# A shorter lead of the max blocks, value products in groups of four steps, and a reordered setup

**Profiler page.** How to read it: one execution, slowest core, us unless ns; L and a number is a source line. 1 busy time by engine, 2 the same in 40 slices (tenths; PEclk the granted TensorE clock), 3 DMA queues, 4 the chain that set the end, 5 groups by cost and what they waited for, 6 DMA issues and landing times.

```text
span 1103.7 us, 21120 instructions
## 1 busy us (share of the span) xinstructions
PE 1020.2 (92%) x7511; PEld 486.4 (44%) x7511; DVE 914.8 (83%) x2098; ACT 743.7 (67%) x1367; POOL 299.0 (27%) x351
## 2 busy tenths in 40 slices
PE   4999899999999999999999999999999899999990
PEld 3543233333433433333343343333235677777770
DVE  6898799899999999979999999999004878777773
ACT  6406687688788778758878877876555656666560
POOL 3301112231341341322134112012002454444441
PEclk9857899799999999969999999999557999999995
DMA  4535513212342332331233223021301577666736
GB/s 121 154 84 191 152 55 132 62 66 68 113 113 59 118 98 73 114 73 54 68 119 106 59 80 69 2 80 41 135 1 55 168 258 256 211 211 222 226 118 244
DMA packets 66599, 127.66 MB, mean 116 GB/s; under 512 B 16310, under 2 KB 40830, under 8 KB 60862
## 3 DMA queue, kind: packets, MB, share of 16 engines
q1 hardware_dynamic: 54222, 95.38, 28.7%
q0 software_dynamic: 10720, 29.70, 7.8%
q10 hardware_dynamic: 1552, 1.23, 0.3%
HBM read 72.30 MB, written 52.86 MB: 113 GB/s over the span
## 4 chain that ended last, share of the span: by engine, by line
PE 64%; DVE 22%; issue 5%; DMA 3%; ACT 2%; SPq 2%; POOL 1%; ACTq 0%; POOLq 0%; DVEq 0%
PE bank L668 23%; PE bank L681 21%; DVE blockmax L917 14%; PE bank L726 5%; PE bank L727 5%; PE bank L728 4%; PE bank L650 2%; DVE hid_l L1162 2%; DVE hid L1155 1%; SPq L547 1%; PE bank L698 1%; PE bank L739 1%; DMA x_in<-y_scratch 1%; ACT xs L237 1%; DMA k_st<-partk 1%
## 5 line engine op out<-in xcount | busy, mean ns | idle before, releaser
L825 ACT ACTIVATE probs<-bank 128x512 f32<-128x512 f32 x1024 | 560.3, 596 | 221.8 <-PE bank L668 178.6
L917 DVE TENSOR_REDUCE blockmax<-bank 128x1 f32<-128x512 f32 x1024 | 639.0, 682 | 38.7 <-PE bank L650 36.3
L650 PE MATMUL bank<-k_st,q_st 48*128 48x512 f32 x1024 | 423.0, 488 | 9.2 <-DVE blockmax L917 5.6
L668 PE MATMUL bank<-q_st,k_st 50*128 50x512 f32 x1024 | 402.7, 474 | 3.0 <-DMA q_st<-m_parts 3.0
L681 PE MATMUL bank<-probs,vh 128*17 128x256 f32 x4096 | 345.4, 412 | 15.0 <-ACT o_sb L833 14.9
L668 PEld LDWEIGHTS bank<-q_st,k_st 50*128 50x128 f32 x1024 | 163.1, 198 | 232.4 <-ACT probs L825 222.9
L650 PEld LDWEIGHTS bank<-k_st,q_st 48*128 48x128 f32 x1024 | 176.0, 196 | 53.2 <-DVE blockmax L917 48.0
L681 PEld LDWEIGHTS bank<-probs,vh 128*17 128x17 f32 x4096 | 69.2, 97 | 201.7 <-ACT probs L825 101.3
L1304 POOL DMA_INDIRECT y_scratch<-y_row,to_row x92 | 99.1, 1078 | 116.7 <-DVE y_row L1196 94.2
L863 ACT ACTIVATE hid<-bank,b_sb 128x512 f32<-128x512 f32 x92 | 63.3, 688 | 55.0 <-PE bank L728 31.6
L1294 POOL DMA_INDIRECT sorted_scratch<-x_row,slot_i x64 | 62.5, 976 | 132.2 <-DVE slot_i L1046 115.1
(11 more groups left out here) (177 smaller groups left out, 741.6 us busy)
## 6 DMA issues: line engine op xcount, KB each, us to landing
w_sb<-w_scratch SPq DMA_DIRECT2D x23, 1024.0 KB, 6.6
sorted_scratch<-blank SPq DMA_DIRECT2D x8, 2112.0 KB, 7.7
w_scratch<-w_hl POOLq DMA_DIRECT2D x24, 512.0 KB, 3.0
w_sb<-w_scratch SPq DMA_DIRECT2D x23, 512.0 KB, 3.7
w_raw<-in_L_ffn_W_dram POOLq DMA_DIRECT2D x24, 256.0 KB, 3.1
x_sb<-sorted_scratch SPq DMA_DIRECT2D x23, 264.0 KB, 3.6
parts_scratch<-partq SPq DMA_DIRECT2D x4, 1024.0 KB
parts_scratch<-partk SPq DMA_DIRECT2D x4, 1024.0 KB
```

The lines of the kernel that those rows point to most:

```text
L650: nc.tensor.matmul(ps_m[s % 3][:], q_st[rows, buf, q:q + P], k_st[rows, buf, 512 * j:512 * j + 512], start=True, stop=True, tile_position= ...
L668: nc.tensor.matmul(ps_s[s % 3][:], k_st[rows, buf, P * t:P * t + P], q_st[rows, buf, q:q + 512], start=True, stop=True, tile_position=(HAL ...
L825: nc.scalar.activation(probs[:, g % PROBS, j, :], ps_s[s % 3][:], ACT.Exp).then_inc(probs_done, 1)
L917: vec.tensor_reduce(blockmax[:, u % 2, c, j:j + 1], ps_m[s % 3][:], AX.X, ALU.max).then_inc(max_done, 1)
```

**Old kernel.**

- median of 3 runs: 1092.13 us (1086.56 to 1105.91)
- the profiled execution: time: 1105.91 us
- its span: 1103.7 us
- TensorE busy: 1020.2 us (92%)
- VectorE busy: 914.8 us (83%)
- ScalarE busy: 743.7 us (67%)
- max block reduce, line 917: 639.0 us, 682 ns each
- exponential, line 825: 560.3 us, 596 ns each
- the chain that ended last, by engine: PE 64%, DVE 22%, issue 5%, DMA 3%

**Reference program.**

```python
xn = layernorm(x)
q, k = (xn @ Wq + bq), (xn @ Wk + bk)          # 8 heads x 16
v = (xn @ Wv + bv)                             # 8 heads x 128
p = softmax(einsum('bhsd,bhtd->bhst', q, k) / sqrt(16))
att = einsum('bhst,bhtd->bhsd', p, v)
x = x + att.reshape(S, B, D, H).sum(-1).reshape(B, S, D)
xn = layernorm(x)
top_vals, top_idx = top_k(xn @ Wg + bg, 2)     # gate over 8 experts
h, g = xn @ W0[e] + b0[e], silu(xn @ W1[e] + b1[e])
x = x + sum over the two e of softmax(top_vals) * ((h * g) @ W2[e] + b2[e])
```

**Modification.**

`LEAD` goes from 64 to 52. A value product call covers four steps (two key tiles, eight products) in place of two steps, and the counts of `pv_done` follow. In the setup VectorE takes the shifts and the statistics ahead of the low part of q, and the statistics run one group less far ahead. The parts of q and k are stored in three pieces for each half of the batch, all from SyncE and all in the setup, where the second half was stored before after the first units; the stack of head 0 and the rows of ones are placed by SyncE too, where the keys and the ones were placed by GpSimd.

```diff
-LEAD = 64
+LEAD = 52
...
-DIRECT_SEM = 16 * 3
+DIRECT_SEM = 16 * 2 * 3
...
-def place_stack(queue, part, w, dst, h, landed):
+def place_stack(sp, part, q_st, k_st, h, landed):
...
-        sp.wait_ge(ql_done, GROUPS // 2)
-        place_stack(sp, part, 0, q_st, 0, stack_landed)
-        store_parts(sp, 0)
-        sp.wait_ge(parts_written[0], 16 * 4)
-        load_stack(sp, parts_d, q_st, k_st, 1, stack_landed)
+        sp.wait_ge(one_set, 1)
+        for h in range(STACKS):
+            for i in range(MROWS):
+                rows, buf = stack_rows(h, ROWS + i, 1)
+                sp.dma_start(k_st[rows, buf, :]..., one_rows[:]).then_inc(ones_landed, 16)
+        for b in range(BATCH):
+            heads = slice(HEADS * b, HEADS * b + HEADS)
+            for first, groups in ((0, 2), (2, 1), (3, 1)):
+                done = 4 * b + first + groups
+                cols = slice(512 * first, 512 * (first + groups))
+                if b == 0 and first == 3:
+                    sp.wait_ge(ql_done, done)
+                    sp.wait_ge(kl_done, done)
+                    place_stack(sp, part, q_st, k_st, 0, stack_landed)
+                for i, (sq, sk) in enumerate(((qh_done, kh_done), (ql_done, kl_done))):
+                    for w, part_done in ((0, sq), (1, sk)):
+                        sp.wait_ge(part_done, done)
+                        sp.dma_start(parts_d[w, heads, i, :, cols], part[w][i][:, b, cols].bitcast(F32)
+                                     ).then_inc(parts_written[b], 16)
+            if b == 0:
+                sp.wait_ge(parts_written[0], 16 * 4 * 3)
+                load_stack(sp, parts_d, q_st, k_st, 1, stack_landed)
...
-        pool.wait_ge(kl_done, GROUPS // 2)
-        place_stack(pool, part, 1, k_st, 0, [key_placed])
-        pool.wait_ge(one_set, 1)
-        pool.wait_ge(one_set, 1)
...
-                pool.dma_start(k_st[rows, buf, :]..., one_rows[:]).then_inc(ones_landed, 16)
...
-        for i in range(-4, GROUPS + 1):
+        for i in range(-3, GROUPS + 1):
+            in_groups(shifts, i + 2)
+            in_groups(statistics, i + 3)
             in_groups(query_low, i - 1)
-            in_groups(statistics, i + 4)
-            in_groups(moments, i + 4)
-            in_groups(variances, i + 4)
+            in_groups(moments, i + 3)
             in_groups(key_low, i - 1)
-            in_groups(shifts, i + 3)
+            in_groups(variances, i + 3)
...
-            if u == 1:
-                store_parts(sp, 1)
+            if u == 0:
+                sp.wait_ge(done["parts"][1], 16 * 4 * 3)
...
-        def value_products(k):
+        def value_products(g):
...
-            pe.wait_ge(probs_done, 2 * k + 2)
-            for c in range(4):
-                last = nc.tensor.matmul(ps_o[VW * c:VW * c + VC, 0:256], vh[..., t, :], probs[...])
+            pe.wait_ge(probs_done, 4 * g + 4)
+            for half in range(2):
+                t = 2 * (g % 8) + half
+                for c in range(4):
+                    last = nc.tensor.matmul(ps_o[VW * c:VW * c + VC, 0:256], vh[..., t, :], probs[...])
             last.then_inc(pv_done, 1)
...
-            if s >= 1 + LAG and (s - 1 - LAG) % 2 == 0 and (s - 1 - LAG) // 2 < STEPS // 2:
-                value_products((s - 1 - LAG) // 2)
+            if s >= 3 + LAG and (s - 3 - LAG) % 4 == 0 and (s - 3 - LAG) // 4 < STEPS // 4:
+                value_products((s - 3 - LAG) // 4)
...
             if j == 0 and g >= PROBS:
-                act.wait_ge(pv_done, 2 * (g - PROBS + 1))
+                act.wait_ge(pv_done, g - PROBS + 1)
```

More of the change, by code:

```diff
@@ L77, in load_stack @@
         sp.dma_start(dst[rows, buf, :].bitcast(F32), src).then_inc(landed[h % STACKS], 16)
-def place_stack(queue, part, w, dst, h, landed):
+def place_stack(sp, part, q_st, k_st, h, landed):
     b, heads = h // HEADS, slice(DK * (h % HEADS), DK * (h % HEADS) + DK)
-    for n, ij in enumerate(PRODUCTS):
+    for n, (i, j) in enumerate(PRODUCTS):
         rows, buf = stack_rows(h, DK * n, DK)
-        queue.dma_start(dst[rows, buf, :].bitcast(F32), part[w][ij[w]][heads, b, :].bitcast(F32)
-                        ).then_inc(landed[h % len(landed)], 16)
+        sp.dma_start(q_st[rows, buf, :].bitcast(F32), part[0][i][heads, b, :].bitcast(F32)
+                     ).then_inc(landed[h % STACKS], 16)
+        sp.dma_start(k_st[rows, buf, :].bitcast(F32), part[1][j][heads, b, :].bitcast(F32)
+                     ).then_inc(landed[h % STACKS], 16)
 def setup_programs(nc, ctx, io, parts_d, keep, stacks, vh, bank):
@@ L137, in setup_programs @@
     parts_written = [sem(f"parts_written{b}") for b in range(BATCH)]
-    ones_landed, key_placed = sem("ones_landed"), sem("key_placed")
+    ones_landed = sem("ones_landed")
     x_t = x.rearrange("b (n p) d -> p (b n) d", p=P)
@@ L147, in setup_sync @@
             sp.dma_start(xs[:, 4 * g:4 * g + 4, :], x_t[:, 4 * g:4 * g + 4, :]).then_inc(x_landed[g], 16)
-        sp.wait_ge(ql_done, GROUPS // 2)
-        place_stack(sp, part, 0, q_st, 0, stack_landed)
-        store_parts(sp, 0)
-        sp.wait_ge(parts_written[0], 16 * 4)
-        load_stack(sp, parts_d, q_st, k_st, 1, stack_landed)
[L155 to L161, removed]
+        sp.wait_ge(one_set, 1)
+        for h in range(STACKS):
+            for i in range(MROWS):
+                rows, buf = stack_rows(h, ROWS + i, 1)
+                sp.dma_start(k_st[rows, buf, :].bitcast(F32).rearrange("a (c s) -> a c s", s=P), one_rows[:]
+                             ).then_inc(ones_landed, 16)
+        for b in range(BATCH):
[15 more added lines that the diff above has]
+                load_stack(sp, parts_d, q_st, k_st, 1, stack_landed)
     def setup_gpsimd(pool):
@@ L397, in turn_biases @@
                             ).then_inc(b_cols, 1)
-    done = dict(xt=xt_done, q=ql_done, k=kl_done, v=v_done, b_all=ball_done, parts=parts_written, ones=ones_landed, key=key_placed)
-    return (setup_sync, setup_gpsimd, setup_scalar, setup_vector, setup_tensor), (turn_biases, store_parts), done
+    done = dict(xt=xt_done, q=ql_done, k=kl_done, v=v_done, b_all=ball_done, parts=parts_written, ones=ones_landed)
+    return (setup_sync, setup_gpsimd, setup_scalar, setup_vector, setup_tensor), turn_biases, done
 def main_stage(nc, ctx, io, weights, out, scratch, keep, stacks):
@@ L427, in main_stage @@
     with ExitStack() as first:
-        programs, (turn_biases, store_parts), done = setup_programs(nc, first, io, parts_d, keep, stacks, vh, bank)
+        programs, turn_biases, done = setup_programs(nc, first, io, parts_d, keep, stacks, vh, bank)
     setup_sync, setup_gpsimd, setup_scalar, setup_vector, setup_tensor = programs
@@ L530, in load_head @@
         def load_head(h):
-            if h == HEADS:
-                sp.wait_ge(done["parts"][1], 16 * 4)
             if h >= STACKS:
@@ L612, in _ @@
             load_block(b)
-        sp.wait_ge(pv_done, STEPS // 2)
+        sp.wait_ge(pv_done, STEPS // 4)
         for i in range(2):
@@ L641, in max_block @@
             if s == 0:
-                pe.wait_ge(done["key"], DIRECT_SEM)
                 pe.wait_ge(done["xt"], GROUPS)
@@ L669, in score_block @@
                              start=True, stop=True, tile_position=(HALF * (h % 2), 0)).then_inc(score_ps, 1)
-        def value_products(k):
-            u, t = k // KEYB, k % KEYB
-            h, g = u // 2, k // 2
-            if k == 0:
+        def value_products(g):
+            u, h = g // 8, g // 16
+            if g == 0:
                 pe.wait_ge(S["zero_done"], 2)
-            if t == 0 and u > 0:
+            if g % 8 == 0 and u > 0:
                 pe.wait_ge(o_done, u)
-            pe.wait_ge(probs_done, 2 * k + 2)
-            for c in range(4):
-                last = nc.tensor.matmul(ps_o[VW * c:VW * c + VC, 0:256], vh[:, h // HEADS, h % HEADS, t, :],
-                                        probs[:, g % PROBS, 2 * (k % 2) + c // 2, 256 * (c % 2):256 * (c % 2) + 256],
-                                        start=(t == 0), stop=(t == KEYB - 1), tile_position=(0, VW * c))
+            pe.wait_ge(probs_done, 4 * g + 4)
+            for half in range(2):
+                t = 2 * (g % 8) + half
+                for c in range(4):
+                    last = nc.tensor.matmul(ps_o[VW * c:VW * c + VC, 0:256], vh[:, h // HEADS, h % HEADS, t, :],
+                                            probs[:, g % PROBS, 2 * half + c // 2, 256 * (c % 2):256 * (c % 2) + 256],
+                                            start=(t == 0), stop=(t == KEYB - 1), tile_position=(0, VW * c))
             last.then_inc(pv_done, 1)
@@ L829, in copy_sums @@
             f = u // 4
-            act.wait_ge(pv_done, KEYB * (u + 1))
+            act.wait_ge(pv_done, 8 * u + 8)
             if u % 4 == 0 and f >= 2:
```

**Effect.** Run time went up by 5.8%.

The changed kernel took 1154.38 us, median of 4 runs (1147.5 to 1160.19), beside 1092.76 us for the kernel before (4 runs, 1086.56 to 1105.91): a ratio of 1.058 (95% interval 1.049 to 1.068), slower.

The account below looks back on a forecast made before the run. VectorE was taken to set the pace in the middle, with TensorE busy at half clock in the tail. Terms -7.3 + 8.6 - 12.4 - 3 - 2 + 9 gave -7 us, so 1085 us, range 1065 to 1108.

Parts of the forecast that it names:

- The short lead: LEAD 52: 12 max blocks fewer before the mixed stretch, -7.3 us; 12 more mixed steps, +8.6; 12 fewer tail steps, -12.4.
- In 192 steps the products queue: First 12 steps of each of 16 heads: max and score products in one half, 0.05 us per step, +9 us.
- unlikely case: Products in one half serialise fully: 0.25 us more in each of 192 steps; slower overall had chance 0.15.
- Longer bursts of value products: Four-step bursts save changes between kinds of product: hidden in the DVE-bound middle, -3 us in slow-clock stretches.
- The setup and stores: At the start: reordered setup and earlier stores save 2 us, a guess.
- predicted other side: Shared-half steps serialise fully, +47 us in place of +9, ending near 1123 us; slower overall had chance 0.15.

Follow-up runs that it names:

- the kernel with groups of two: The changed kernel (LEAD 52, its own setup and stores) with value products back in groups of two steps: 1159.25 us, ratio 1.079 to the kernel before.

**Why the prediction was wrong.**

The main cause of the slowdown is LEAD 52: with the changed kernel's LEAD put back to 64 alone, it took 1116.7 us in place of 1154.4, and LEAD 52 alone in the kernel before made it about 90 us longer (ratio 1.084 to its 1073.0 us). With 52 the max block and the score block of 12 steps in every 64 lie in the same half of TensorE's rows and go one after the other; the row maxima have 12 steps less to arrive; and the clock falls more often. The second cause, 39 us where LEAD is 64 (1073.0 to 1112.9 us), is the longer group of value products. Their prices do not add: both together, with the old setup, took 1160.0 us.

Step by step:

- *The short lead saves 7.3 us in the lead, costs 8.6 in the middle and saves 12.4 in the tail.* The count of steps holds, the price of the tail does not. Its 1.03 us per step came from a run whose tail was at half clock (0.52). The mean clock of this kernel's shorter runs, 0.948 to 0.955 against 0.916 in the traced one, leaves no room for that. At full clock a step of the tail takes 0.64 us, and LEAD 52 saves 8 us there (33.1 against 40.9 us, changed kernel with LEAD 52 and with 64). That is a miss of 4 us. Beside the traced run the changed kernel gained 33.5 us in the tail, and the result still went the other way.
- *In 192 steps the products queue, at 0.05 us per step, +9 us.* The mechanism was right and this term was mis-sized. With LEAD 52 alone, two such steps take 1.70 us against 1.22 at full clock: 0.24 us per step, 46 us in all, which is the 0.25 that the prediction kept for its unlikely case. In the changed kernel, with its longer bursts, four units at full clock take 99.2 us against 95.1 with LEAD 64: 0.17 us per shared step, about 33 us for 192. Three banks did not absorb it; the longer bursts took off a part. On top come two costs that had no term. One is the clock. With the heads laid out so that 512 steps share a half, LEAD staying at 64, the kernel took 1348 to 1403 us against 1073 to 1085: 275 us or more, where 512 x 0.24 is 123; the units at half clock hold the rest. The changed kernel has such falls too, as at 0.54 from 303 to 314 us. The other is the wait for row maxima at the start: TensorE stood still for 12.03 us with LEAD 52 alone, against 3.0 with 64.
- *Longer bursts of value products save 3 us and hide where VectorE sets the pace.* The sign was wrong. Groups of four alone, with LEAD 64, cost 39 us. VectorE had no slack to hide in: it is fed through three banks, and a burst of 1.0 us after a wait for ScalarE makes four steps last 2.73 us where 2.44 had done for TensorE, and 2.5 (20.0 us for 32 steps) for VectorE. It cost nothing beside LEAD 52, where a group of four whose steps all share a half takes 3.07 us by the trace and two groups of two take 3.40, and where the kernel with groups of two spent 165 us at half clock against 122.
- *The setup and stores save 2 us, a guess.* They cost: the first max block came 7.7 us later, and the first score block waited 8.15 us for row maxima which SyncE issued only behind the stores. With LEAD 64, which leaves the rows 12 steps more, they cost 4 us in the time (1116.7 against 1112.9).

The predicted other side, full queueing for +47 us and 1123 us, was the right direction and still too small, since it held neither the groups' cost nor the clock's nor the wait for row maxima.

The Trainium skill, page "TensorE: Matmul & The Clock Gate", section "Part 3: Packing small matmuls — row/col tiling", says that products of small depth run at the same time when they lie in different groups of rows. The trace of the kernel before agrees: with score and max product in halves of their own the starts are 416.24 and 416.25.

How the cost of LEAD 52 divides can be estimated from the lengths of the units in the traces. In the changed kernel, against the same with LEAD 64 (38 us), 13 us lie in the first four units of 32 steps (102.7 against 89.3 us), which hold the stall of 8.15 us, and 33 in the other 27 (679.3 against 646.6), of which some 8 are the longer units in which the clock fell; the tail gives back 8. With LEAD 52 alone, of some 90 us, about 31 lie in the first four units (124.1 against 92.8), about 40 are queueing and about 29 falls of the clock in the other 27, and the tail gives back 9.

What stays open: no run took away the falls of the clock or the stalls at the start by themselves, so these parts are estimates; and why the clock falls in one unit or run and not in another of the same kernel. The tail of the kernel before ran at half clock in the traced run, while all six traces with LEAD 52, or with LEAD 64 and groups of four, have it at 1.00, the one with 512 shared steps has it at 0.50, and its own shorter runs, by their mean clock, cannot have had it at half.

**What to carry to other kernels.**

A distance between two streams of work can carry more than latency: where two products run side by side because they lie in different rows of the array, price any change of the distance by the steps in which they meet in the same rows, at the full extra time of the product (0.24 us here, 0.17 with the longer bursts), and expect more where the clock falls with it. The same distance is also the time that small transfers have to arrive, so look at both. Before work is gathered into longer bursts on an engine that feeds others, compare the burst and what it waits for with what the buffers hold: here three banks carried bursts of 0.6 us and not of 1.0. A queue that serves urgent rows should not hold a row of stores ahead of them. And before a term is priced from a trace, see whether that run's mean clock and time are those of the kernel's other runs: here a tail at half clock was 25 us that the shorter runs did not have.

**What the hardware showed that was not expected.**

The granted clock fell while TensorE's records showed it busy all the time. In the kernel with shared halves it went from 1.00 (752 to 760 us, busy 8.00 of 8) to 0.50 (770 to 780, busy 10.00 of 10), and stayed there to 817, the products' spacing going from 0.24 to 0.43 us. In the changed kernel it fell to 0.54 from 303 to 314 us, just after a stretch in which TensorE was busy 1.73 of 3.00 us, and was back at 0.99 by 314 to 320. So a half-clock stretch followed both a gap and an unbroken stretch of queued products. While it lasts VectorE and ScalarE wait: from 770 to 817.2 us VectorE was busy 24.84 of 47.20 us, in the unit before it 23.96 of 31.70.
